# First layer: the output projection as three fp32r products on a hi and a lo half of y

### What does this kernel compute?

```python
y = ys + D * xh                                   # scan output, reshaped to [B, tokens, 1024]
y = y * silu(z)
y = y * rsqrt(mean(y * y, -1) + EPS) * rms_w
out = einsum('bld,cd->blc', y, out_proj_w)        # [B, tokens, 512]
c = einsum('bchw,oc->bohw', img(out), conv2d_w) + conv2d_b
c = relu(batch_norm(c));  x = x + c
```

### Which lines change?

`Oout` becomes three fp32r products per tile: hi half of y with the hi half of the weights, hi with lo, lo with hi. ScalarE writes the hi half of y (`Ohi`, behind its copy of the state `bd`), GpSimd the lo half (`Olo`). The square moves behind stage `a1` on ScalarE and overwrites `yb`; the tree of sums works in `yb`; `Oss` comes after `Oout`. The setup splits the folded weights into `wch` (ScalarE) and `wcl` (VectorE); `wcf` is laid into the buffer `gx`.

```diff
-        wcf = sb("wcf", [P, NZ, C])
+        wch = sb("wch", [P, NZ, C], F32R)
+        wcl = sb("wcl", [P, NZ, C], F32R)
...
+            wcf = gx[:, 0].rearrange("p k n -> p (k n)").rearrange("p (d n) -> p d n", n=C)
...
+            fold_out, fold_hi = c0.enter_context(nc.semaphore("fold_out")), c0.enter_context(nc.semaphore("fold_hi"))
...
+                    for dk in range(NZ):
+                        act.wait_ge(fold_out, dk + 1)
+                        nc.scalar.copy(wch[:, dk, :], wcf[:, dk, :]).then_inc(fold_hi, 1)
                 def _(pe):
...
-                        nc.vector.scalar_tensor_tensor(wcf[:, dk, :], gps[dk][:, :], rmsw[:, dk:dk + 1], bn[:, 3, :], ALU.mult, ALU.mult)
+                        nc.vector.scalar_tensor_tensor(wcf[:, dk, :], gps[dk][:, :], rmsw[:, dk:dk + 1], bn[:, 3, :], ALU.mult, ALU.mult).then_inc(fold_out, 1)
+                    for dk in range(NZ):
+                        v.wait_ge(fold_hi, dk + 1)
+                        nc.vector.tensor_tensor(wcl[:, dk, :], wcf[:, dk, :], wch[:, dk, :].bitcast(F32), ALU.subtract)
...
-        sq = sb("sq", [P, NZ, P])
+        yh = sb("yh", [P, NZ, P], F32R)
+        yl = sb("yl", [P, NZ, P], F32R)
...
-        PE_ORDER = "e0 xa xb e1 gb a0 F1 a1 dx F2 yo d0 a2 Oss Oout d1 a3 F3 d2 st F4 d3 F5".split()
+        PE_ORDER = "e0 xa xb e1 gb a0 F1 a1 dx F2 yo d0 a2 Oout Oss d1 a3 F3 d2 st F4 d3 F5".split()
-        ACT_ORDER = "e0 e1 a0 F0 Osq bd F1 a1 F2 a2 F6 a3 F3 F4 F5".split()
+        ACT_ORDER = "e0 e1 a0 F0 bd Ohi F1 a1 Osq F2 a2 F6 a3 F3 F4 F5".split()
...
-        POOL_ORDER = "s0 Ot dec F1 Or F2".split()
+        POOL_ORDER = "s0 Olo Ot dec F1 Or F2".split()
...
         peZ = Count(sem("pe_z"), [f"z{d}" for d in range(NZ)])
-        peO = Count(sem("pe_o"), per_chunk("ss", "out"))
+        peO = Count(sem("pe_o"), per_chunk("out", "ss"))
...
         actZ = Count(sem("act_z"), [f"th{d}" for d in range(NZ)])
-        actO = Count(sem("act_o"), per_chunk("sq"))
+        actO = Count(sem("act_o"), per_chunk("hi", "sq"))
-        poolO = Count(sem("pool_o"), per_chunk("t4", "t2", "t1", "r"))
+        poolO = Count(sem("pool_o"), per_chunk("lo", "t4", "t2", "t1", "r"))
...
                 def stage_o(t, p, s, c, mode):
+                    if s == "Olo":
+                        actO.wait(pool, t, f"hi_{c}")
+                        poolO.inc(nc.gpsimd.tensor_tensor(yl[:, :, :].rearrange("p d i -> p (d i)"), yb[:, :, :].rearrange("p d i -> p (d i)"), yh[:, :, :].rearrange("p d i -> p (d i)").bitcast(F32), ALU.subtract), f"lo_{c}")
                     if s == "Ot":
-                        poolO.inc(nc.gpsimd.tensor_tensor(sq[:, 0:4], sq[:, 0:4], sq[:, 4:8], ALU.add), f"t4_{c}")
+                        poolO.inc(nc.gpsimd.tensor_tensor(yb[:, 0:4], yb[:, 0:4], yb[:, 4:8], ALU.add), f"t4_{c}")
-                        poolO.inc(nc.gpsimd.tensor_tensor(sq[:, 0:2], sq[:, 0:2], sq[:, 2:4], ALU.add), f"t2_{c}")
+                        poolO.inc(nc.gpsimd.tensor_tensor(yb[:, 0:2], yb[:, 0:2], yb[:, 2:4], ALU.add), f"t2_{c}")
-                        poolO.inc(nc.gpsimd.tensor_tensor(sq[:, 0], sq[:, 0], sq[:, 1], ALU.add), f"t1_{c}")
+                        poolO.inc(nc.gpsimd.tensor_tensor(yb[:, 0], yb[:, 0], yb[:, 1], ALU.add), f"t1_{c}")
                     if s == "Or":
...
                     if s == "Oss":
-                        mm = nc.tensor.matmul(out[:, 0:2], sq[:, 0], ones[:, 0:2], start=True, stop=True)
+                        mm = nc.tensor.matmul(out[:, 0:2], yb[:, 0], ones[:, 0:2], start=True, stop=True)
                     if s == "Oout":
-                        dveO.wait(pe, t, f"yg_{c}")
+                        poolO.wait(pe, t, f"lo_{c}")
                         for d in range(NZ):
-                            mm = nc.tensor.matmul(out[:, :], yb[:, d, :], wcf[:, d, :], start=(d == 0), stop=(d == NZ - 1))
+                            nc.tensor.matmul(out[:, :], yh[:, d, :], wch[:, d, :], start=(d == 0), stop=False)
+                            nc.tensor.matmul(out[:, :], yh[:, d, :], wcl[:, d, :], start=False, stop=False)
+                            mm = nc.tensor.matmul(out[:, :], yl[:, d, :], wch[:, d, :], start=False, stop=(d == NZ - 1))
...
                 def stage_o(t, p, s, c, mode):
+                    if s == "Ohi":
+                        dveO.wait(act, t, f"yg_{c}")
+                        prev(peO, act, t, "out", c)
+                        actO.inc(nc.scalar.copy(yh[:, :, :].rearrange("p d i -> p (d i)"), y), f"hi_{c}")
                     if s == "Osq":
-                        dveO.wait(act, t, f"yg_{c}")
-                        prev(peO, act, t, "ss", c)
-                        actO.inc(nc.scalar.activation(sq[:, :, :].rearrange("p d i -> p (d i)"), y, ACT.Square), f"sq_{c}")
+                        poolO.wait(act, t, f"lo_{c}")
+                        actO.inc(nc.scalar.activation(y, y, ACT.Square), f"sq_{c}")
...
                     if s == "Oyg":
-                        prev(peO, v, t, "out", c)
-                        prev(actO, v, t, "sq", c)
+                        prev(peO, v, t, "ss", c)
                     if s == "Orv":
```

### Where does the old version spend its time?

How to read it: one execution, slowest core, us unless ns; L and a number is a source line. 1 busy time by engine, 2 the same in 40 slices (tenths; PEclk the granted TensorE clock), 3 DMA queues, 4 the chain that set the end, 5 groups by cost and what they waited for, 6 DMA issues and landing times. The chain is left out here.

```text
span 4536.2 us, 55301 instructions
## 1 busy us (share of the span) xinstructions
PE 4007.8 (88%) x19160; PEld 2827.2 (62%) x19160; DVE 2786.4 (61%) x5240; ACT 1687.8 (37%) x2714; POOL 820.9 (18%) x985
## 2 busy tenths in 40 slices
PE   2699999999999999999958999999812999999998
PEld 1466666666666666666635666666512777777776
DVE  5576666777666777766635666666674554555553
ACT  1354444454444444444422222222101444444442
POOL 3121222121221212122110000000011122222221
PEclk9799999999999999999979999999855999999999
DMA  8222222322222222232120111111202454555543
GB/s 317 101 101 84 101 99 87 106 92 97 95 94 99 94 102 96 87 103 92 66 90 13 64 59 58 57 57 48 78 32 62 151 152 136 159 156 155 145 137 84
DMA packets 162511, 454.56 MB, mean 100 GB/s; under 512 B 21784, under 2 KB 24168, under 8 KB 161856
## 3 DMA queue, kind: packets, MB, share of 16 engines
q1 hardware_dynamic: 143824, 402.47, 25.4%
q0 software_dynamic: 18416, 48.55, 5.0%
HBM read 372.00 MB, written 79.44 MB: 100 GB/s over the span
## 5 line engine op out<-in xcount | busy, mean ns | idle before, releaser
L590 PE MATMUL ring<-xnh,wt 128*128 128x512 f32 x1152 | 486.9, 423 | 9.3 <-ACT xnh L737 6.5
L592 PE MATMUL ring<-xnh,wt 128*128 128x512 f32 x1152 | 461.4, 401 | 0.0
L591 PE MATMUL ring<-xnl,wt 128*128 128x512 f32 x1152 | 461.3, 400 | 0.0
L700 PE MATMUL ring<-wcf,yb 128*128 128x512 f32 x1024 | 457.7, 600 | 0.0
L929 DVE SCALAR_TENSOR_TENSOR cv<-raw,cw,cv 128x512 f32<-128x512 f32 x432 | 355.3, 822 | 97.2 <-ACT cv L773 81.7
L969 DVE TENSOR_TENSOR es<-es,gm 128x512 f32<-128x512 f32 x256 | 206.5, 812 | 310.4 <-ACT es L797 310.3
L1847 ACT CAST wdh<-wdr 128x1024 fp32r<-128x1024 f32 x176 | 184.2, 1048 | 470.8 <-PE psD L1832 289.2
L700 PEld LDWEIGHTS ring<-wcf,yb 128*128 128x128 f32 x1024 | 190.7, 191 | 215.8 <-issue 215.8
L1917 DVE TENSOR_TENSOR wdl<-wdr,wdh 128x1024 fp32r<-128x1024 f32 x176 | 215.2, 1224 | 178.0 <-ACT wdh L1847 178.0
L1945 DVE TENSOR_TENSOR al<-av,ah 128x512 fp32r<-128x512 f32 (+1 forms) x176 | 121.8, 692 | 326.5 <-ACT ah L1864 326.5
L590 PEld LDWEIGHTS ring<-xnh,wt 128*128 128x128 f32 x1152 | 223.3, 194 | 113.1 <-issue 50.4
(11 more groups left out here) (309 smaller groups left out, 8107.0 us busy)
## 6 DMA issues: line engine op xcount, KB each, us to landing
wt<-win_split SPq DMA_DIRECT2D x288, 512.0 KB, 3.2
wdr<-in_w_down SPq DMA_DIRECT2D x176, 512.0 KB, 3.8
wur<-in_w_up SPq DMA_DIRECT2D x32, 682.5 KB, 5.3
rows<-xrow SPq DMA_DIRECT2D x64, 272.0 KB, 2.1
gx<-in_x_ch SPq DMA_DIRECT2D x8, 2048.0 KB, 14.0
xc<-in_x_ch SPq DMA_DIRECT2D x16, 1024.0 KB, 5.0
xres<-in_x_tok SPq DMA_DIRECT2D x64, 256.0 KB, 3.7
tokens<-xres SPq DMA_DIRECT2D x64, 256.0 KB, 2.0
```

Source lines behind the costliest of these rows:

```text
L590: nc.tensor.matmul(out[:, :], wt[:, s, 0, q], xnh[:, i, :], start=(i == 0), stop=False)
L591: nc.tensor.matmul(out[:, :], wt[:, s, 0, q], xnl[:, i, :], start=False, stop=False)
L592: mm = nc.tensor.matmul(out[:, :], wt[:, s, 1, q], xnh[:, i, :], start=False, stop=(i == KC - 1))
L700: mm = nc.tensor.matmul(out[:, :], yb[:, d, :], wcf[:, d, :], start=(d == 0), stop=(d == NZ - 1))
```

### How fast was the old version?

| | before |
|---|---|
| median of 3 runs (lowest to highest) | 4541.09 us (4536.38 to 4543.2) |
| profiled execution: own time, span | 4538.06 us, 4536.2 us |
| TensorE busy | 4007.8 us (88%) |
| VectorE busy | 2786.4 us (61%) |
| ScalarE busy | 1687.8 us (37%) |
| GpSimd busy | 820.9 us (18%) |
| granted TensorE clock, mean | 0.943 of full speed |
| the projection, line 700, all chunks | 457.7 us busy, 1024 records |

### What was expected?

The prediction took TensorE to set the pace in the first layer. From 4541 us it took 90 for the shorter projection, added 20 for the late tree and GpSimd beside VectorE and 5 for the setup: 4476 us, range 4452 to 4510.

### What happened to the run time?

New time over old: 1.0297, so slower.

The kernel became slower: 4675.64 us (4673.69 to 4676.43) against 4540.99 us (4536.38 to 4543.2), a ratio of 1.0297 with a 95% interval of 1.0279 to 1.0315. The profiled execution has a span of 4673.4 us, 137 us more than before, and the loss lies in the first layer: its last y is written at 2451.5 us instead of 2303.1.

The account below looks back on a forecast made before the run.

Parts of the forecast that it names:

- The projection's length: First layer's output projection: 24 fp32r products starting 0.23 us apart take 5.7 us per chunk, instead of 7.11 us in fp32.
- The gain "directly on the bounding engine": First layer, TensorE: the output projection gives up 1.4 us in each of 64 chunks, 90 us in all.
- The 20 us taken back for the late tree and for GpSimd beside VectorE: First layer: 20 us lost to the tight square-and-sums chain before the sum of squares and to GpSimd possibly slowing VectorE.
- "No wait" for the lo half: First layer, before the projection: hi and lo done by about 1243.3, projection starts at 1246.56, so no wait.
- The rival that the prediction named: Late square and tree make TensorE wait 3 us per chunk, 192 us against 85 saved: about 4648 us; slower 0.05.
- The setup's 5 us: Setup, VectorE: eight added subtractions, about 5.4 us, precede a chain the first block waits for; 5 us added.

### Why was the prediction wrong?

The prediction was 4476 us, with 0.92 for faster; 4675.6 us was measured. The main cause: the change made VectorE's and ScalarE's chain longer, in chunks that this chain already paced. In chunk 2 VectorE needed 35.04 us from one y to the next before and needs 39.88 us after; TensorE, relieved of 1.3 us per chunk, waits for it, and loses clock behind the waits. The largest single part is GpSimd's new subtraction for the lo half: without it the kernel took 4567.6 us, 29 us more than before instead of 135. Two steps of the prediction failed, the gain and the cost beside it; they are the second and the third point here.

- **The projection's length** was right: 24 fp32r products 0.23 us apart, 5.8 us measured against 5.7 forecast and 7.11 before.
- **The gain "directly on the bounding engine" failed.** The prediction took 90 us off because TensorE's instructions stand back to back around the projection. With only the products and the hi copy put into the kernel before, square, sums and banks as they were and no subtraction on GpSimd, the kernel took 4508.7 us: 28.5 us gained, where 90 less 5 for the setup would be 85. The gapless stretch was true of that stretch; over the chunk VectorE's list was as full, with under 1.2 us idle at a time, and its 35 us from one y to the next did not change (35.07 us). The 7.1 us of fp32 products had hidden the end of that list: with the shorter projection alone, TensorE's waits for the masks rose from 18.5 to 60.1 us (from 300 to 2300 us). That kernel has ScalarE's hi copy too, 1.05 us more per chunk, and no run takes the copy's part out.
- **The 20 us taken back for the late tree and for GpSimd beside VectorE** were the larger miss: the two, with the bank that the prediction left out, cost 163 us. From the products alone, 28.5 us below the kernel before, the parts add up as follows, each read against the kernel before on its own chip. The square and its tree moved behind, and the sum of squares after the projection, with the banks as before and no subtraction, leave 12 us of the gain (4526.7 us). The banks in the changed order turn that into a loss of 29 us (4567.6 us). GpSimd's subtraction, running but with projection and square not waiting for it, makes the loss 87 us (4624.0 us), and waited for, 135 us (4675.6 us). That is 16, 41, 58 and 48 us. The parts depend on each other: putting the banks back with the subtraction in place returned 56 us, not 41.
- **GpSimd beside VectorE.** Three convolution steps take 4.36 us beside the subtraction and 2.33 us alone, while GpSimd ran 2.39 us in that time; VectorE's reads of PSUM kept their 0.68 us beside a like subtraction. The Trainium skill states this in "SBUF — State Buffer", section "Who interferes with whom": a VectorE instruction with two SBUF inputs contends with a GpSimd instruction that reads SBUF. By the same section of the Trainium skill, one with at most one SBUF input, outside VectorE's 2-port modes, does not contend. The trace agrees, with the numbers of this paragraph. Part of the contention was there before and has only moved: before, the same three steps stood beside the tree of sums and took 3.63 us. The tree now runs beside VectorE's small work on `dt`, where eight instructions went from 2.00 to 4.05 us. How much the subtraction cost was a matter of the place: with one more subtraction of that size in the kernel before, beside the PSUM reads, the time stayed within noise (4539.8 against 4538.8 us). In the changed kernel the subtraction stands behind two ScalarE copies and meets the masks and the convolutions.
- **"No wait" for the lo half** held for TensorE (12.5 us in the whole run), but ScalarE waits for it too, before the square: 26.7 us from 300 to 2400 us, in chunk 1 1.91 us ahead of the rounds with VectorE that lead to the masks. The prediction did not look at that reader.
- **The bank** was not in the prediction at all. With `Oout` ahead of `Oss` the ring gives the projection the bank that the sum of squares had, which is needed again one piece earlier. TensorE then stood 4.21 us in front of it in chunk 2, 69.7 us in all from 300 to 2400 us. With the two banks given out as before, order unchanged, the kernel took 4617.1 us.
- **The rival that the prediction named**, TensorE waiting 3 us per chunk for the sum of squares, did not occur: no such wait is among TensorE's in the steady chunks. Its time, 4648 us, came near by chance.
- **The setup's 5 us** was right: eight subtractions, 4.90 us, and the first chunk 5.9 us later.

What stays open is how the 48 us for being waited for and the 58 us for running beside VectorE divide exactly, since the subtraction that projection and square did not wait for was also shorter (2.05 against 2.58 us), and GpSimd's tree still followed it in its list.

### What carries over to other kernels?

An engine without gaps in one stretch does not bound the whole round: before taking work from it, measure how long the round of each in-order engine is, from one of its stages to the same stage in the next round. If a second engine's round is as long, little of the gain is left: here 28.5 us of 85. And when stages are reordered in a shared ring of banks, look who gets which bank, and let the bank that is needed again first go to the stage whose reader is done first.

### What did the runs show of the hardware?

A stretch without work on TensorE costs twice here. At 1305.7 to 1309.8 us it had nothing to do, and the twelve products behind it started 0.43 us apart at a granted clock of 0.50 (1.2 GHz), while 0.23 us apart at 1.00 (2.4 GHz) is the pace at 1300 and again from 1316 us. Over 600 us the mean granted clock fell from 0.99 to 0.93 as idle time rose from 19 to 58 us.

An fp32 product of 128x512 takes 0.89 us here (7.11 us for eight), three fp32r products of the same shape 0.7 us (5.8 us for 24): the split pays on TensorE, but only by a fifth.
